# Four gathers instead of ten in the last batch of each edge stage

**Profile.** How to read it: one execution, slowest core, us unless ns; L and a number is a source line. 1 busy time by engine, 2 the same in 40 slices (tenths; PEclk the granted TensorE clock), 3 DMA queues, 4 the chain that set the end, 5 groups by cost and what they waited for, 6 DMA issues and landing times. The chain is left out here.

```text
span 3496.2 us, 56508 instructions
## 1 busy us (share of the span) xinstructions
PE 2608.9 (75%) x12404; PEld 2110.9 (60%) x12405; DVE 2097.1 (60%) x4839; ACT 1229.9 (35%) x2826; POOL 1675.5 (48%) x1709
## 2 busy tenths in 40 slices
PE   4687888875887888637992558888888726599993
PEld 3566666654666666437992336666666515599993
DVE  4677777764777677564225648888888775511113
ACT  3333333333333333211330035666656312133331
POOL 0677777705777777102551037777777200022220
PEclk9677777786777677757996778888888866699997
DMA  4566666515666665043775157787877202355555
GB/s 95 157 161 153 160 156 159 144 32 143 156 157 155 156 155 148 25 157 114 212 210 120 56 163 232 229 232 225 233 221 229 85 5 108 119 182 183 182 181 145
DMA packets 211581, 536.17 MB, mean 153 GB/s; under 512 B 61729, under 2 KB 102028, under 8 KB 203331
## 3 DMA queue, kind: packets, MB, share of 16 engines
q0 software_dynamic: 96192, 284.94, 31.5%
q1 hardware_dynamic: 112643, 248.77, 22.9%
q10 hardware_dynamic: 2688, 1.82, 0.2%
HBM read 495.45 MB, written 39.94 MB: 153 GB/s over the span
## 5 line engine op out<-in xcount | busy, mean ns | idle before, releaser
L761 POOL DMA_INDIRECT e_rowbuf<-row_tab,e_idx x1440 | 1432.7, 995 | 822.8 <-DMA e_gates<-gate_tab 368.1
L128 PE MATMUL e_p_z<-e_rowbuf,e_hot 125*126 125x264 f32 (+2 forms) x2880 | 929.2, 479 | 23.7 <-DVE e_rowbuf L1027 17.1
L128 PEld LDWEIGHTS e_p_z<-e_rowbuf,e_hot 125*126 125x126 f32 x2880 | 648.5, 236 | 178.1 <-issue 40.3
L128 PE MATMUL e_p_q<-z,e_codet 125*125 x960 | 319.5, 496 | 75.9 <-issue 58.2
L833 ACT ACTIVATE e_zb<-e_p_z 30x264 f32<-30x264 f32 (+1 forms) x480 | 174.7, 379 | 517.7 <-PE e_p_z L128 514.4
L1561 ACT ACTIVATE x_ht<-x_p_h,x_pack 128x128 f32<-128x128 f32 x704 | 201.2, 368 | 439.2 <-PE x_p_h L128 439.2
L128 PEld LDWEIGHTS x_p_h<-x_xt,x_pack 128*128 128x128 f32 x2816 | 337.6, 194 | 6.0
L128 PE MATMUL x_p_h<-x_xt,x_pack 128*128 128x128 f32 x2816 | 338.0, 277 | 0.0
L128 PE MATMUL x_p_y<-x_w,x_ht 128*128 x1408 | 323.4, 379 | 0.0
L128 PEld LDWEIGHTS e_p_q<-z,e_codet 125*125 125x125 f32 x960 | 229.5, 249 | 138.1 <-issue 89.3
L1482 POOL DMA_INDIRECT y_tab<-x_yb,x_home x120 | 119.4, 995 | 395.8 <-DVE x_yb L1589 392.5
(11 more groups left out here) (294 smaller groups left out, 3026.7 us busy)
## 6 DMA issues: line engine op xcount, KB each, us to landing
e_codet<-code_tab SPq DMA_DIRECT2D x144, 610.4 KB
x_pack<-in_pack SPq DMA_DIRECT2D x56, 1030.0 KB, 5.2
x_pack<-in_pack SPq DMA_DIRECT2D x64, 516.0 KB, 3.6
e_rowbuf<-row_tab,e_idx POOLq DMA_INDIRECT x1440
x_got<-y_tab SPq DMA_DIRECT2D x20, 560.0 KB
x_w<-in_w SPq DMA_DIRECT2D x16, 512.0 KB, 9.5
x_w<-in_w SPq DMA_DIRECT2D x8, 1024.0 KB, 12.8
row_tab<-kv SPq DMA_DIRECT2D x26, 250.0 KB
```

The source lines that it names most:

```text
L128: return nc.tensor.matmul(*args, **kw)
L761: g.indirect_dma_start(out=rowbuf[k][:, q, 0:ATT[l]["ROW"]], out_offset=None, in_=row_tab[l], in_offset=bass.IndirectOffsetOnAxis(ap=idx[k ...
```

**Old kernel.**

- median of 3 runs: 3501.13 us (3500.22 to 3503.43)
- the profiled execution: its own time, its span: 3497.91 us, 3496.2 us
- mean granted TensorE clock: 0.787
- busy, share of the span: PE / DVE / POOL / ACT: 75% / 60% / 48% / 35%
- gathers of rows (L761), all three stages: 1440 on POOL, 1432.7 us busy, 995 ns mean
- idle time of DVE ahead of L995 (first use of a batch's rows, stages l = 0 and 1) put down to the gathers: 175.7 us in 48 waits, longest 12.0 us
- idle time of DVE ahead of L967 (the same, stage l = 2) put down to the gathers: 21.6 us in 1 wait

**Computes.**

```python
def gat_layer(h, W, a_src, a_dst, src, dst, concat):     # called twice: 4 heads, 1 head
    hp = (h @ W.T).reshape(n, nh, nf)
    e = (hp[src] * a_src).sum(-1) + (hp[dst] * a_dst).sum(-1)
    e = jnp.where(e > 0, e, NEG_SLOPE * e)
    e_max = jax.ops.segment_max(e, dst, num_segments=n)
    ex = jnp.exp(e - e_max[dst])
    e_sum = jax.ops.segment_sum(ex, dst, num_segments=n)
    alpha = ex / (e_sum[dst] + 1e-16)
    out = jax.ops.segment_sum(hp[src] * alpha[..., None], dst, num_segments=n)
...
score = jnp.einsum('ehd,ehd->eh', q[dst], k[src]) * SCALE    # second graph layer, 8 heads
ex = jnp.exp(score - mx[dst])
attn = ex / denom[dst]
h_new = jax.ops.segment_sum(attn[:, :, None] * v[src], dst, num_segments=n)
...
x = x + _L0_gnn_ref(_layernorm(x)); x = x + _L0_ffn_ref(_layernorm(x))
x = x + _L1_gnn_ref(_layernorm(x)); x = x + _L1_ffn_ref(_layernorm(x))
```

**Modification.** The last batch of each edge stage issues `LAST` gathers instead of `G` (10), and VectorE waits for that many. LAST = (213 + 25 - 1) * 2 - 47 * 10 = 4. The six tiles of the three groups beyond the 237th are still computed, on the rows that the buffer held before. Since the last batch now stands apart from GpSimd's loop, that loop covers 47 batches in turns of three: 45 in the loop and two behind it, where 48 were all in the loop before.

```diff
--- before.py
+++ after.py
@@ -36,6 +36,7 @@
 NB = 48
 NGRP = NB * GG
 NS = NGRP * S
+LAST = (NT2 + NW - 1) * S - (NB - 1) * G
 PC = 2
 PQ = NGRP // PC
 HEAD = W
@@ -753,16 +754,17 @@
 
                 @block.gpsimd
                 def _(pool):
-                    def gather(n, k, r):
+                    def gather(n, k, r, count=G):
                         pool.wait_ge(s_ld[k], r * 32 + 32)
-                        for q in range(G):
+                        for q in range(count):
                             pool.wait_ge(s_z, n * G + (q + 1))
                             pool.sem_inc(s_go, 1)
                             g.indirect_dma_start(
                                 out=rowbuf[k][:, q, 0:ATT[l]["ROW"]], out_offset=None, in_=row_tab[l],
                                 in_offset=bass.IndirectOffsetOnAxis(ap=idx[k][:, q:q + 1], axis=0)
                             ).then_inc(s_rows[k], 16)
-                    over(pool, 0, NB, K, gather)
+                    over(pool, 0, NB - 1, K, gather)
+                    gather(NB - 1, (NB - 1) % K, (NB - 1) // K, LAST)
 
                 @block.scalar
                 def _(act):
@@ -969,14 +971,14 @@
                                         p_q[q][:].rearrange("p (r d) -> p r d", r=2),
                                         ALU.mult).then_inc(s_mul, 1)
 
-                    def batch(n, k, r, wins=None, ahead=True):
+                    def batch(n, k, r, wins=None, ahead=True, count=G):
 
                         def add_before(lo, hi):
                             if wins is not None:
                                 for q in range(lo, hi):
                                     add_up(n - 1, (k - 1) % K, q, wins, ahead)
 
-                        dve.wait_ge(s_rows[k], r * (16 * G) + 16 * G)
+                        dve.wait_ge(s_rows[k], r * (16 * G) + 16 * count)
                         if dots:
                             multiply(n, k, 0)
                             for q in range(NG):
@@ -1040,7 +1042,8 @@
                         for k in range(K):
                             batch(i * K + (k + 1), *slot(0, i, k + 1, K), wins[k * GG:(k + 1) * GG])
                     for n in range(turns * K + 1, NB):
-                        batch(n, n % K, n // K, windows_of(mybir.EngineType.DVE, n - 1), ahead=n - 1 + K < NB)
+                        batch(n, n % K, n // K, windows_of(mybir.EngineType.DVE, n - 1), ahead=n - 1 + K < NB,
+                              count=G if n < NB - 1 else LAST)
                     wins = windows_of(mybir.EngineType.DVE, NB - 1)
                     for g in range(GG):
                         add_up(NB - 1, (NB - 1) % K, g, wins, False)
```

**Forecast.** GpSimd's unpaused gathers were taken to set the pace in the first two edge stages. Gains of 1.2 + 2.9 + 0 = 4.1 us gave 3501.1 - 4.1 = 3497.0 us, range 3492.5 to 3501.5.

**Outcome.** Run time stayed within half a per cent, down by 0.29%.

The changed kernel takes 3490.90 us in the median of eight runs (3486.66 to 3495.79); the kernel before takes 3501.27 us in the eight runs beside it (3497.65 to 3506.02). The ratio is 0.9971 with a 95% interval of 0.9960 to 0.9982: 10.2 us less (3501.27 x 0.0029), and between 6.3 and 14.0 us by the interval.

The account below looks back on a forecast made before the run.

Parts of the forecast that it names:

- the one forecast: Ends of the first two edge stages: dropping six gather issues, 7.5 us, shortens each only by VectorE's otherwise uncovered wait.
- a term of zero: All stages: arithmetic, matmuls and additions stay, on old rows for six tiles, so nothing else is removed.
- 1.2 us in stage one: End of stage one: TensorE was ready sooner than the scores, so VectorE's whole 1.20 us wait comes back.
- 2.9 us in stage two: End of stage two: of VectorE's 4.88 us wait, 2.9 us come back and 2.0 are lost queueing for busy TensorE.
- No gain in the third stage: End of stage three: last gather issued at 2740.02, VectorE reaches that batch at 2752.83 without waiting; 0 us back.
- the smaller load on the transfer engines: Transfer engines: the small load taken off them frees nothing that waits, so no gain.
- The way to slower: GpSimd code behind its loop: fetching stalls 6 us in each of two stages, giving 3509 us; slower by over 0.2%: 0.06.
- the 8% for a gain above 0.2%: Whole kernel: chance 0.08 of faster by over 0.2%, against 0.86 for within 0.2%.

**Why the prediction was wrong.**

The three sums over edges are three edge stages of 48 batches each. "Opening" is the first instruction of VectorE that uses the last batch's rows; all times are counted from the stage's first gather.

**The cause was the one forecast, but only half of what it does.** The kernel became 10.2 us faster because VectorE opens the last batch of the first two edge stages without waiting for six gathers that nobody needs: it opens at 602.3 us instead of 606.3 in the mean of seven traces. About half of the gain is that opening, less a queue on TensorE, and about half is that TensorE's matmuls behind it then run at a higher clock. The prediction had the first half, and that nothing comes back at the end of the third stage. The runs bear this out. With all six spare gathers still issued, but into a buffer that VectorE does not wait for, the kernel took 0.9978 of the time before (0.9969 to 0.9987), so it is the wait and not the work of the gathers. Four gathers in the third stage alone gave 1.0003 (0.9994 to 1.0012), in the first alone 0.9978 (0.9968 to 0.9989), in the second alone 0.9982 (0.9973 to 0.9992).

**The size was wrong: 4.1 us forecast, 10.2 us measured (6.3 to 14.0).** The step that failed most is the one that said that all matmuls and additions stay, so that nothing else gets shorter: a term of zero. The work did stay, but it ran faster. TensorE's rows at the end of the second stage, where the two transposes of the last batch's scores are L900, in the kernel before:

```profile
1408.22 2.34 PE L128 MATMUL e_p_q<-dwin,e_codet 125*125 x20 [0.26 <-issue]
1410.42 3.67 PE L128 MATMUL e_p_z<-e_rowbuf,e_hot 125*126 125x258 f32 x8
1417.00 0.37 PE L900 MATMUL e_p_turn<-ident,e_sc 125*5 125x125 f32 x2 [2.90 <-DVE e_sc L1000]
1417.21 3.57 PE L128 MATMUL e_p_z<-e_rowbuf,e_hot 125*126 125x258 f32 x8
1420.71 0.38 PE L907 MATMUL e_p_turn<-ident,e_mx 5*125 5x5 f32 x2
1421.02 1.14 PE L128 MATMUL e_p_z<-e_rowbuf,e_hot 125*126 125x258 f32 x4
1423.89 6.28 PE L128 MATMUL e_p_z<-e_rowbuf,e_hot 125*126 125x258 f32 x20 [1.73 <-issue]
```

and in the changed kernel (transposes in L902):

```profile
1406.27 2.34 PE L129 MATMUL e_p_q<-dwin,e_codet 125*125 x20 [0.25 <-issue]
1408.47 2.63 PE L129 MATMUL e_p_z<-e_rowbuf,e_hot 125*126 125x258 f32 x8
1410.90 0.63 PE L902 MATMUL e_p_turn<-ident,e_sc 125*5 125x125 f32 x2
1411.32 2.78 PE L129 MATMUL e_p_z<-e_rowbuf,e_hot 125*126 125x258 f32 x8
1414.03 0.38 PE L909 MATMUL e_p_turn<-ident,e_mx 5*125 5x5 f32 x2
1414.34 1.14 PE L129 MATMUL e_p_z<-e_rowbuf,e_hot 125*126 125x258 f32 x4
1417.20 4.60 PE L129 MATMUL e_p_z<-e_rowbuf,e_hot 125*126 125x258 f32 x20 [1.73 <-issue]
```

The eight `e_p_z` matmuls behind the transposes took 3.57 us before and 2.78 after, the last twenty 6.28 and 4.60. The windows from the transposes to the stage's last addition (PEclk is the granted clock, 1.00 being full speed), first in the kernel before:

```profile
core 0: us, PE busy (x) PEld busy (x) DVE busy (x) ACT busy (x) POOL busy (x), PEclk, DMA share, GB/s
1417.00:1430.73 13.73, 11.44 (x36) 8.26 (x36) 7.77 (x16) 3.32 (x10) 0.00 (x0) 0.75 0.00 0
```

and then in the changed kernel:

```profile
core 0: us, PE busy (x) PEld busy (x) DVE busy (x) ACT busy (x) POOL busy (x), PEclk, DMA share, GB/s
1410.90:1422.36 11.46, 9.17 (x37) 6.91 (x35) 7.48 (x15) 3.69 (x11) 0.00 (x0) 0.90 0.00 0
```

The same stretch of work takes 13.73 us at a granted clock of 0.75 and 11.46 us at 0.90: of TensorE's two levels, 1.2 and 2.4 GHz, the slow one holds for less of it. Over 14 stage ends in seven traces the two cases do not overlap. Where VectorE waited for ten tiles the stretch took 12.3 to 15.4 us at a clock of 0.58 to 0.86, where it waited for four 10.4 to 11.9 us at 0.90 to 1.00. The last twenty matmuls alone took 6.3 to 7.3 us in every end with ten and 4.6 to 4.7 us in every end with four. The means of the whole stretch are 14.0 and 11.5 us, so this term is about 2.6 us a stage and 5 us in all, where the prediction had zero.

The page "TensorE: Matmul & The Clock Gate" of the Trainium skill, in Part 1, on the clock gate, says that the clock is binary, half or full. The durations here agree: the same twenty small matmuls take 2.34 us where the granted clock is 0.98 or 1.00 and 4.20 us where it is 0.50.

What differs ahead of that stretch is that TensorE stood idle. Just before the transposes it had waited 1.50 to 4.02 us in all eight ends with ten gathers, and at most 0.13 us in all six with four. That the idle time is what lowers the clock fits these rows but was not isolated by a run. Earlier in the stage the clock scatters alike in both cases: between the openings of the last two batches it is 0.63 to 0.92 with ten and 0.50 to 0.93 with four. A rival is that the old rows of the six tiles make the difference, since every kernel with four gathers computes on them. Two things speak against it. The eight matmuls right behind the transposes belong to the batch before the last, whose rows are the same in all kernels, and they too went from 3.4 to 2.7 us in the mean of the 14 ends. And in the third stage, where old rows came in and VectorE had no wait to lose, the tail stayed as it was: 19.2 and 19.3 us at a clock of 0.82 in the changed kernel and in the one with four gathers in the third stage alone, against 19.1 to 19.4 us at 0.82 with ten.

**The two terms that the prediction did have** were the wait less what a queue on TensorE eats: 1.2 us in stage one with no queue, and 2.9 us in stage two, 4.88 less 2.0.

The first was read from the one wait of 1.20 us in the trace of before. That trace happened to show the shortest of these waits. GpSimd's stream of gathers is steady: the last batch opens 605.2 to 607.5 us after the first gather in every trace with ten. VectorE and TensorE run up to it with a slack that varies: the same wait in the first stage is 1.20, 2.04, 3.38 and 3.81 us in four traces of kernels that keep its ten gathers, here the two longest (with four gathers in the second, and in the third stage alone):

```profile
701.55 0.20 DVE L1000 TENSOR_TENSOR e_prod<-e_rowbuf,e_p_q 125x40 f32<-125x40 f32 x1 [3.38 <-DMA e_rowbuf<-row_tab,e_idx]
...
700.09 0.20 DVE L1000 TENSOR_TENSOR e_prod<-e_rowbuf,e_p_q 125x40 f32<-125x40 f32 x1 [3.81 <-DMA e_rowbuf<-row_tab,e_idx]
```

It is short where the batch before the last had opened late (596.5 and 596.9 us after the first gather, waits of 1.20 and 2.04) and long where that was early (593.7 and 592.8 us, waits of 3.38 and 3.81). With four gathers the last opening came at 600.7 to 602.6 us, 4.6 us sooner in the mean. But in this stage too there was a queue: from the opening to the transposes 2.3 to 2.9 us passed instead of 0.6, so the transposes came 2.6 us sooner, not 1.2.

In stage two they came 2.3 us sooner in the mean, not far from the 2.9 forecast: the opening moved by 3.5 us and the queue ate 1.2. It scatters, from nothing (0.51 us from opening to transposes, as before) to 2.8 us (3.33). Together the two terms came to 4.9 us against 4.1. That they lie so close is in part luck, as the first had both its wait and its queue too small, and as the openings of so few traces are uncertain by a microsecond or two.

By the times, the change in the first stage alone was worth 3.9 to 11.2 us, which the term of 1.2 us misses. In the second stage alone it was worth 2.8 to 9.5 us, which does not exclude 2.9.

Single executions scatter. In the profiled execution with the change in the second stage alone, the clock was 0.50 over the 11.2 us before the last opening, that opening waited 1.42 us for TensorE, and the stage was only about 1 us shorter. In the kernel that still issues the six gathers, into their own buffer, it was the other way, with the whole stretch from the opening to the last addition at full clock (second row):

```profile
core 0: us, PE busy (x) PEld busy (x) DVE busy (x) ACT busy (x) POOL busy (x), PEclk, DMA share, GB/s
1402.90:1411.90 9.00, 8.46 (x43) 7.18 (x44) 6.43 (x13) 1.79 (x6) 6.87 (x8) 0.80 0.39 105
1411.90:1422.90 11.00, 8.54 (x38) 6.18 (x37) 8.19 (x19) 3.71 (x12) 1.66 (x2) 1.00 0.13 36
```

**No gain in the third stage** was right: 1.0003 (0.9994 to 1.0012). That the smaller load on the transfer engines is worth nothing was borne out as well: in the first two stages the load was all still there in the kernel that sends the six gathers to their own buffer, whose interval holds the whole gain.

**The way to slower** was that fetching the code behind GpSimd's shortened loop would stall it by 6 us in each of two stages. It did not happen. With the loop cut and all ten gathers kept the ratio was 0.9992 (0.9984 to 1.0001), and the last gathers were issued 604.8 and 603.6 us after the first, against 603.6 in both stages before.

**The range** of 4.5 us to either side, and the 8% for a gain above 0.2%, took both terms as if one execution gave them exactly, and had no room for a third. Waits that range from 1.2 to 3.8 us between executions of the same stage should have widened it, and upward in gain above all: the 1.20 us stood behind a batch that had itself opened late.

**What to carry to other kernels.**

When an engine with a steady stream sets the pace, the wait for its last item is the slack of the other engines at that moment, and one execution shows one draw of it. Compare the pace setter's last item, counted from the start of the stage, with when the followers could have been ready in several batches, not with the one idle time before the last. Where the wait also holds up TensorE, do not carry over the lengths of the matmuls behind it: take the clock that they ran at, and compare from the same instruction to the end in several traces.

**What the runs showed of the hardware.**

A gather's row on GpSimd is not its landing: in the kernel before the last one of the second stage ended at 1414.67 us (1413.73 and 0.94), and VectorE, which waited for it, started at 1416.48, 1.81 us later. The page "Perfetto Trace Analysis" of the Trainium skill, in its section "DMA Instruction — SWDGE (GPSIMD)", says that the profiled end of such an instruction is the end of descriptor generation, not of the data's move. This trace agrees, by those 1.81 us.

Leaving out gathers at a stage's end brought the last opening forward only down to the point where VectorE stopped waiting for them: with one gather the last batch opened 603.7 and 600.0 us after the first gather, with four 602.6 and 600.7. The kernel's time agrees, with 0.9969 (0.9957 to 0.9982) against 0.9971, though its interval would allow some microseconds more.
